# A GpSimd clear of a spare tile behind each row gather in a graph network kernel

## The edit

A tile of 128x128 f32 is set aside, which nothing reads. Behind each indirect DMA of the gathers, GpSimd waits for its own earlier steps (the clear before, from the second one on) and then writes zeros to that tile. The next gather does not wait for the clear by a semaphore. There are 196 gathers in each of the five passes, so 980 clears.

```diff
@@ -149,6 +149,7 @@
         ident = sb("ident", [P, P])
+        spacing = sb("spacing", [P, P])
         ident_b = sb("ident_b", [P, P], BF16)
@@ -1945,6 +1946,8 @@
                             out=xg[:, s, k, :], out_offset=None, in_=table,
                             in_offset=bass.IndirectOffsetOnAxis(ap=src_row[:, t:t + 1], axis=0),
                             bounds_check=bound - 1, oob_is_err=False).then_inc(c_gathered[s].sem, 16)
+                        pool.wait_ge(steps_g.sem, steps_g.so_far())
+                        pool.memset(spacing[:, :], 0.0).then_inc(steps_g.one(), 1)
```

## The computation

```python
def conv(h, W, b):                       # second layer, three times
    msg = h[src] * ns[src, None]
    agg = jax.ops.segment_sum(msg, dst, num_segments=n)
    return agg * nd[:, None] @ W + b
h1 = jax.nn.relu(conv(x, W1, b1)) + (x @ Wr1 + br1)
h2 = jax.nn.relu(conv(h1, W2, b2)) + (h1 @ Wr2 + br2)
out = conv(h2, W3, b3)
...
def _layer(h, e, src, dst, W1, W2, W3):  # third layer, twice
    msg = (h[src] + e) @ W1.T
    deg = jax.ops.segment_sum(jnp.ones(src.shape[0], h.dtype), dst, num_segments=n)
    agg = jax.ops.segment_sum(msg, dst, num_segments=n)
    neigh = agg / jnp.maximum(deg, 1.0)[:, None]
    iso = (deg == 0)[:, None]
    self_msg = jnp.where(iso, h @ W3.T, h @ W2.T)
    return _leaky(neigh + self_msg)
```

## Where the time went without the edit

| what | value |
|---|---|
| median of 3 runs | 3718.78 us (3718.47 to 3718.97) |
| profiled execution, its own time | 3723.07 us |
| its span in the trace | 3720.9 us |
| PE (TensorE matmul) busy | 2613.8 us, 70% |
| DVE (VectorE) busy | 2759.5 us, 74% |
| ACT (ScalarE) busy | 1957.7 us, 53% |
| POOL (GpSimd) busy | 2060.1 us, 55%, 1978 instructions |
| DMA traffic | 653.96 MB, mean 176 GB/s |
| gathers of the five passes, first and last start | 1834.3 us and 3291.6 us into the span |

### Profiler output for the unedited kernel

The page is one execution under the profiler, slowest core; times in us unless marked ns, Lnnn a source line. Parts: engine busy times, 40 slices in busy tenths (PEclk is TensorE's granted clock), DMA queues, the critical chain, the costliest instruction groups (busy, mean ns, idle before and its releaser), DMA issues. The chain is left out here.

```text
span 3720.9 us, 57765 instructions
## 1 busy us (share of the span) xinstructions
PE 2613.8 (70%) x14819; PEld 1967.1 (53%) x14819; DVE 2759.5 (74%) x7978; ACT 1957.7 (53%) x5767; POOL 2060.1 (55%) x1978
## 2 busy tenths in 40 slices
PE   4558783699947677779587878877768757877531
PEld 1224442466535555557466656655557757776530
DVE  8989994444479799999556667779868858878542
ACT  0003331477612466669656666768867747776110
POOL 5537775577200233334377577667737767730776
PEclk7569997799979888899789989977879989988555
DMA  2234554777469544433266577777768879943321
GB/s 68 76 82 143 149 147 127 204 246 246 146 190 327 187 136 137 137 111 98 94 185 208 181 230 241 230 223 242 236 187 268 268 227 279 281 149 112 99 88 45
DMA packets 521870, 653.96 MB, mean 176 GB/s; under 512 B 99208, under 2 KB 292294, under 8 KB 521544
## 3 DMA queue, kind: packets, MB, share of 16 engines
q1 hardware_dynamic: 455688, 549.38, 46.8%
q0 software_dynamic: 65856, 100.90, 10.1%
HBM read 436.87 MB, written 241.92 MB: 182 GB/s over the span
## 5 line engine op out<-in xcount | busy, mean ns | idle before, releaser
L1619 POOL DMA_INDIRECT look<-table_d,ids x196 | 196.6, 1003 | 628.6 <-DVEq L1595 584.0
L1944 POOL DMA_INDIRECT xg_c<-r_d,src_row x392 | 411.4, 1049 | 172.6 <-issue 115.5
L2702 POOL DMA_INDIRECT out<-x_f,out_row x196 | 201.6, 1029 | 176.6 <-DVE x_f L2768 117.8
L1944 POOL DMA_INDIRECT xg_c<-x1d_d,src_row x196 | 217.4, 1109 | 104.9 <-issue 59.4
L1944 POOL DMA_INDIRECT xg_c<-x2d_d,src_row x196 | 201.1, 1026 | 113.2 <-issue 59.4
L929 POOL DMA_INDIRECT xd<-in_x,ids x196 | 216.9, 1106 | 71.7 <-issue 53.5
L1944 POOL DMA_INDIRECT xg_c<-g1d_d,src_row x196 | 203.7, 1039 | 78.7 <-issue 59.4
L554 POOL DMA_INDIRECT rows_d<-row,slot_i x196 | 203.7, 1039 | 67.7 <-issue 51.2
L2058 ACT ACTIVATE term_c<-xg_c,scale 128x128 f32<-128x128 f32 x392 | 125.2, 391 | 174.4 <-DMA xg_c<-x1d_d,src_row 104.2
L1963 DVE TENSOR_TENSOR_SCAN agg_t_c<-flags_c,agg_t_c,term_t_c 128x512 f32<-128x512 bf16 x96 | 123.1, 1282 | 105.9 <-ACT term_t_c L2042 57.6
L327 POOL DMA_INDIRECT xs<-in_x_vec,node_i x132 | 131.6, 997 | 101.7 <-DVE hot_hi L363 63.7
(11 more groups left out here) (482 smaller groups left out, 9107.2 us busy)
## 6 DMA issues: line engine op xcount, KB each, us to landing
flags_c<-cont_d SPq DMA_DIRECT2D x245, 128.0 KB
xm<-rows_d SPq DMA_DIRECT2D x49, 512.0 KB
m_d<-m_c SPq DMA_DIRECT2D x98, 256.0 KB
r_d<-r_c SPq DMA_DIRECT2D x98, 256.0 KB
m_in_c<-m_d SPq DMA_DIRECT2D x98, 256.0 KB
e_c<-rows_d SPq DMA_DIRECT2D x98, 256.0 KB
x_f<-in_x SPq DMA_DIRECT2D x67, 256.0 KB
out<-x_f SPq DMA_DIRECT2D x67, 256.0 KB
```

The lines of the kernel that those rows point to most:

```text
L1619: pool.indirect_dma_start(out=look[:, t, :], out_offset=None, in_=table_d[:, :], in_offset=bass.IndirectOffsetOnAxis(ap=ids[:, 0, t:t + 1] ...
L1944: pool.indirect_dma_start(out=xg[:, s, k, :], out_offset=None, in_=table, in_offset=bass.IndirectOffsetOnAxis(ap=src_row[:, t:t + 1], axis=0),
L2702: pool.indirect_dma_start(out=out[:, :], out_offset=bass.IndirectOffsetOnAxis(ap=out_row[:, t:t + 1], axis=0), in_=x4[:, n % SF, k, :], in ...
```

## Forecast, written ahead of the run

GpSimd's gathers set the pace of the five passes. Clears of 201 us plus 29 us for handling and start make 230 us; less 23 and 20 us absorbed, +187 us gives 3906 us, range 3730 to 3980 us.

## Timing with the edit

Change in run time: +2.2%.

The changed kernel takes 3809.22 us (median of 8 runs, 3799.85 to 3812.35) against 3722.52 us for the kernel before in the same comparison (8 runs, 3718.47 to 3734.28). The ratio is 1.0225, with a 95% interval of 1.021 to 1.024: slower, by about 84 us. The prediction had the direction, and its 3906 us lies 97 us too high.

A forecast was written before the change was run, and what follows sets the result against it.

The forecast's parts named there:

- GpSimd paces the passes: Five neighbour passes: GpSimd goes from gather to gather, 980 gathers of 1.055 us with 0.30 us issue between, while consumers wait.
- the exception that the prediction allowed for: Third pass: consumers hardly wait for gathers (ScalarE 12.0 us at 5), so half of 46 us is absorbed, 23 us.
- The price of a clear: GpSimd, behind each gather: 0.205 us per 128x128 f32 clear, 201 us for 980, plus 0.03 us each for handling and start.
- the wait ahead of each clear costs nothing by itself: GpSimd, before each clear: the previous clear is over a microsecond old; 0.03 us allowed for handling and clear's start, 29 us.
- a clear comes on top of the gap: Between gathers in the five passes: the 980 clears are new GpSimd time, 230 us in all before absorption.
- the other reading: Rival, between gathers: the 0.30 us issue runs beside the 0.205 us clear, so little is added; about one in four.
- absorbed in or behind the third pass: Third pass: half of the 46 us stays off the path, 23 us, as its consumers hardly wait.
- absorbed elsewhere: The other passes: queues of ready groups take another 20 us off the path.
- The third pass absorbs a part: Third pass: its consumers hardly wait, so half of the 46 us is absorbed, 23 us.

## Looking back

### Why the prediction was right in direction and too high

**The main cause of the slowdown.** GpSimd's gathers set the pace of the five passes over the edges, and a clear behind each gather starts the next one later, by less than its own length. From one gather's start to the next it was 1.30 us before (0.997 + 0.305 us of issue) and 1.39 us with the clear (1.006 + 0.22 + 0.165). 0.09 us for each of 980 gathers is 88 us; with the slower ones among them GpSimd's work in the passes grew by 102 us. About 16 us are given back behind the third pass and 6 in other waits, which makes 81 us, and the kernel came out 84 us slower, 2.25% (2.1 to 2.4%). With the length of the clear alone changed, the time followed it: one column 0.18% above the kernel before, 64 columns 1.13%, 128 columns 2.25%, 512 columns 10.19%. With the wait and the tile alone and no clear it was 0.00% (-0.15 to +0.14%). TensorE's granted clock is not the cause: it was 0.87 before and 0.86 after in the passes, and outside them the kernel took the same time.

**That GpSimd paces the passes: right.** The prediction read it from gathers that follow each other with only issue time between, while ScalarE and VectorE wait for them. When the clears grew from 217.3 to 530.3 us, by 313.0 us, the profiled span grew by 298.9 us. The end of the third pass is the exception that the prediction allowed for.

**The price of a clear: right.** It was taken as 0.205 us from a clear of the same shape at the kernel's start, plus 0.03 us; it is 0.222 us. That the wait ahead of each clear costs nothing by itself holds to within the noise: waits for steps long done cost -6 to +5 us together, and one-column clears with the waits of the change 1 to 12 us, clears included. With waits for the clear four gathers back the kernel grew by 76 us instead of 84, so a price of the order of 10 us isn't ruled out.

**That a clear comes on top of the gap: wrong, and this is the step that failed.** The prediction's sum laid 0.235 us for each clear onto the cadence of 1.30 us and gave one chance in four to the other reading, that the clear vanishes in the gap. Neither is true. The trace with a one-column clear shows a floor under the time from one gather's end to the next one's start: 0.12 us of clear and 0.19 us of gap, again 0.31 us. At 64, 128 and 512 columns the gap behind the clear stays at 0.165 us, and the clear adds what it has over 0.305 - 0.165 = 0.14 us. In those runs the median gather also took 1.002 to 1.006 us instead of 0.997, up to another 0.01 us each. So for the change:

```
term                                    predicted        by the runs
clear on GpSimd, each                   0.235 us         0.222 us
hidden in the gap between gathers       0                0.14 us
the gather itself, each                 0                +0.01 us (0.997 -> 1.006 us)
added to gather to gather, x980         230 us           88 us (1.39 - 1.30 us)
absorbed in or behind the third pass    23 us            15.8 us (waits 53.8 -> 38.0 us)
absorbed elsewhere                      20 us            about 6 us (other waits of GpSimd)
```

The growth forecast was 187 us, and it was 84. The first miss, 230 - 88 us, is worth 142 us: the step was a term taken as nothing, the part of the clear that hides. The absorption, taken as 43 us and measured at about 21, pulled the other way by some 22 us. The 88 us also go by medians: summed over the trace, gathers, clears and issue time of the passes grew by 102 us, as the slowest gathers and gaps are in that sum, and that is another 14 us the other way. Together 142 - 22 - 14 = 106 us, against 187 - 80 = 107 us by the two traces.

**The third pass absorbs a part: right, and so is its mechanism.** The prediction let half of that pass's clear time be absorbed, as its consumers hardly wait for the gathers. In the traces of before and after, its gathers took 281.4 us from first to last instead of 260.0, 21.4 us more, and the wait behind it gave back 15.8 us, so about three quarters. With the clears in that pass alone its gathers' slower cadence should have cost 196 x 0.09 = 18 us; the kernel took 6.6 us more (1 to 10 us), and the wait for the load behind the pass fell by 12.8 us.

**Three pairs, three gaps.** Between a clear and the gather behind it the profile shows 0.16 to 0.17 us, between two gathers 0.30 us, and between a gather and a clear none. One price for each instruction doesn't describe these three gaps.

**What stays open.** The traces show that the floor of 0.30 us counts from the end of a gather as the profile puts it (the gap is the same behind gathers of 1.0 and of 2.0 us); they don't show what GpSimd or its sequencer does in that time. The Trainium skill, page "Perfetto Trace Analysis", section "DMA Instruction — SWDGE (GPSIMD)", says that the end in the profile is when the last of the two cores has written its last descriptor, and that the instruction finishes executing after that; no run here shows whether that work is the floor. Nor is it known why some gathers take 1.3 to 2.0 us: 70 of the 980 before, together 44 us above the median, and 108 with 64-column clears, 60 us above it. Why the median gather grows by 0.005 to 0.009 us with clears of 64 columns and more isn't known either.

### What to carry to other kernels

A gap marked "issue" between two like instructions can be a floor that runs beside other work, and need not be a price paid after it: a short instruction put into it adds only max(0, its length + its own gap - the old gap). Here that is 0.222 + 0.165 - 0.305 = 0.08 us, with another 0.01 us from the gathers themselves, and a clear of 0.12 us left the cadence as it was. To see which it is, put the shortest instruction there and read start to start in the timeline. Where an engine paces a pass, look at the wait at the pass's end too: here it gave back 15.8 of the 21.4 us that the third pass lost.

### What the runs showed of the hardware

- Indirect DMAs of 128 rows, issued one behind the other from GpSimd, start every 1.30 us (0.997 + 0.30 us), and a one-column clear between them (0.12 + 0.19 us) leaves that as it is. The 0.30 us counts from the end of the gather, also behind gathers of 1.3 to 2.0 us.
- A GpSimd clear of f32 on 128 partitions behind a gather took 0.118 us for 1 column, 0.166 for 64, 0.219 for 128 and 0.539 for 512: about 0.11 us and 0.83 ns a column. It starts with no gap at the end of the gather.
- A GpSimd wait for its own step of one gather back holds its sequencer: the register moves ran 1.5 us ahead of their gathers at the end instead of 16 us, 5.6 us with waits for the step four gathers back, and 16.6 us with waits for steps long done. With one-column clears, waits and clears together cost 1 to 12 us of 3724.
